# Group sums put together in memory, two groups of 11 gathered chunks to a step, table rows stored unit by unit

### Which function is being tuned?

```python
h = jnp.maximum(_layernorm(x, axis=-1), 0.0)          # x: 12500 x 128, f32
degs = segment_sum(ones, dst, N)                      # 200,000 edges, dst is sorted
norm = jnp.maximum(degs, 1.0) ** (-0.5)
edge_in = jnp.concatenate([h[dst], h[src]], axis=-1)
msg = (norm[src] * norm[dst])[:, None] * (edge_in @ W.T + b)
out = x + segment_sum(msg, dst, N)
```

### What does the change do?

1. The groups are 11 and 11, so a step takes 22 gathered chunks and 13 by a block: 44 steps, a rest of 11 chunks behind them, 991 gathered chunks in all.
2. The PSUM accumulator of three tiles is gone. The summed rows of a group are written by SyncE straight to their nodes' rows of a new array `sums` in memory, one DMA after the other. A node shared with the next group is carried over: one f32 matmul with a selection of a single column adds the one shared node to row 0 of the next sum. A block keeps one f32 placing matmul.
3. To finish a tile, SyncE loads x, the own rows and the rows of `sums`, all three per tile, once the turn's groups have been placed; x is updated where it was loaded.
4. The table is stored unit by unit (4 tiles), except for one of the seven passes, and no longer one whole pass at a time for the first five.
5. More checks of the input are made, on GpSimd and ScalarE; the one-hot matrix for placing shrinks from 384 to 128 columns and is made for blocks only.

```diff
-    STORES = [(FIRST_UNIT[i], FIRST_UNIT[i + 1]) for i in range(PASSES - 2)]
-    STORES += [(u, u + 1) for u in range(FIRST_UNIT[PASSES - 2], NU)]
+    STORES = [(u, u + 1) for u in range(FIRST_UNIT[3])] + [(FIRST_UNIT[3], FIRST_UNIT[4])]
+    STORES += [(u, u + 1) for u in range(FIRST_UNIT[4], NU)]
...
-    GS = (12, 11)
+    GS = (11, 11)
...
+    sums = nc.dram_tensor("sums", ((TILES + 2) * P, D + 1), f32, kind="Internal").ap()
...
@@ SyncE
-                for t in range(3):
-                    load_xz(t)
-                for t in range(TILES):
-                    r = rows_of(t)
-                    sp.wait_ge(out_ready, t + 1)
-                    sp.dma_start(out[t * P:t * P + r, :], o_st[t % 3][0:r, :]).then_inc(stored[t % 3], 16)
-                    if t + 3 < TILES:
-                        load_xz(t + 3)
+                sp.wait_ge(lists_done, 1)
+                def place_group(v):
+                    sp.wait_ge(row_ready, v + 1)
+                    first = sp.value_load(ev_i[0:1, v:v + 1], min_val=0, max_val=N - 1)
+                    if v:
+                        sp.wait_ge(placed, 16 * v)
+                    else:
+                        sp.wait_ge(zeroed, 48)
+                    sp.dma_start(sums[bass.ds(first, P), :], rows[v % 3][:, 0:D + 1]).then_inc(placed, 16)
...
+                for r in range(TURNS):
+                    for v in EVS_OF[r]:
+                        place_group(v)
+                    tiles = [t for v in EVS_OF[r] for t in DONE[v]]
+                    for t in tiles:
+                        load_own(t)
+                    if tiles:
+                        sp.wait_ge(placed, 16 * (EVS_OF[r][-1] + 1))
+                    for t in tiles:
+                        load_sums(t)
+                    for t in tiles:
+                        sp.wait_ge(out_ready, t + 1)
+                        sp.dma_start(out[t * P:t * P + rows_of(t), :], x_st[t % 3][0:rows_of(t), :]).then_inc(stored[t % 3], 16)
...
@@ VectorE: sum_parts keeps its three additions; the one-hot is made for blocks only
-                    V.tensor_scalar(OH2[v % 2][:, 0:n], NODES[:, 0:n], RB[:, v:v + 1], -float(t0 * P), ALU.subtract,
-                                    ALU.is_equal).then_inc(stage_ready, 1)
+                    if kind == "P":
+                        V.tensor_scalar(OH2, NODES[:, 0:P], RB[:, g:g + 1], None, ALU.is_equal).then_inc(stage_ready, 1)
+                def block_rows(v):
+                    dve.wait_ge(staged, EV[v][1] + 1)
+                    dve.wait_ge(placed, 16 * (v - 2))
+                    V.tensor_copy(rows[v % 3][:, 0:D + 1], STAGE[:, 0:D + 1]).then_inc(row_ready, 1)
+                def finish(t):
+                    dve.wait_ge(tile_loaded[t % 3], 48 * (t // 3 + 1))
...
-                        for n, v in enumerate(evs):
-                            if j == 3 + 2 * n:
-                                finish(v)
+                        for v in evs:
+                            if j == 4 and EV[v][0] == "P":
+                                block_rows(v)
+                            if j == 9:
+                                for t in DONE[v]:
+                                    finish(t)
...
@@ TensorE
-                    for t in range(t0, high_tile(c0, k) + 1):
-                        last = T.matmul(acc_slot(t), OH2[v % 2][:, (t - t0) * P:(t - t0 + 1) * P], rows[v % 2][:, 0:D + 1],
-                                        start=False, stop=False, skip_group_check=True)
+                def carry(v, bank):
+                    pe.wait_ge(row_ready, v + 1)
+                    return T.matmul(bank[0:1, 0:D + 1], sel[:, v:v + 1], rows[v % 3][:, 0:D + 1], start=False,
+                                    stop=(bank is STAGE), skip_group_check=True)
+                def stage_block(v):
+                    pe.wait_ge(stage_ready, EV[v][1] + 1)
+                    pe.wait_ge(p_summed, EV[v][1] + 1)
+                    T.matmul(STAGE[:, 0:D + 1], OH2, block_row[:, 0:D + 1], start=True, stop=False, skip_group_check=True)
+                    carry(v - 1, STAGE).then_inc(staged, 1)
...
-                        for n, v in enumerate(evs):
-                            if j == 2 + 2 * n:
-                                stage_group(v)
+                        for v in evs:
+                            if j == 2 and EV[v][0] == "P":
+                                stage_block(v)
+                            if j == 5 and r < len(RG) and v == evs[-1]:
+                                carry(v, RSUM).then_inc(carried, 1)
```

More of the change, by code:

```diff
@@ L57, in gnn_layer @@
     NU = len(UNITS)
-    STORES = [(FIRST_UNIT[i], FIRST_UNIT[i + 1]) for i in range(PASSES - 2)]
-    STORES += [(u, u + 1) for u in range(FIRST_UNIT[PASSES - 2], NU)]
+    STORES = [(u, u + 1) for u in range(FIRST_UNIT[3])] + [(FIRST_UNIT[3], FIRST_UNIT[4])]
+    STORES += [(u, u + 1) for u in range(FIRST_UNIT[4], NU)]
+    STORE_ENDS = [u9 for _, u9 in STORES]
     PASS_OF = [i for i in range(PASSES) for _ in range(FIRST_UNIT[i], FIRST_UNIT[i + 1])]
@@ L240, in gnn_layer @@
                       for i in range(2))
+        ahead_by = EX[:, o0 + S * (GP + 1):o0 + S * (GP + 1) + len(EV) - 1]
+        past = rel[:, S * GP:S * GP + CS + S * GATHERED]
         first_i, beyond = rel.bitcast(i32), rel[:, 0:S * GP].rearrange("p (s k) -> p s k", k=GP)
@@ L261, in gnn_layer @@
         IOTA = in_x(HI * 16 // 2).bitcast(f16).rearrange("p (h w) -> p h w", w=16)
[L262 to L266, removed]
+        rows = [in_x(ROW) for _ in range(3)]
+        block_row = in_x(ROW)
+        OH2 = in_x(P)
+        x_st = [in_x(D) for _ in range(3)]
         z_st = [in_x(D) for _ in range(3)]
-        o_st = [in_x(D) for _ in range(3)]
+        s_st = [in_x(ROW) for _ in range(3)]
+        hi_step = s_st[0][:, 0:HI]
         loP = in_x(S * GP)
@@ L273, in gnn_layer @@
         srci = sb("srci", [P, CH], i32)
-        RB = sb("RB", [P, len(EV)], f32)
+        RB = sb("RB", [P, S], f32)
+        evb = sb("evb", [P, len(EV)], f32)
+        sel = sb("sel", [P, len(EV) - 1], f32)
+        ev_i = sb("ev_i", [1, len(EV)], i32)
         off_i = sb("off_i", [P, S * GP], i32)
@@ L289, in gnn_layer @@
         limits = sb("limits", [P, 5], f32)
-        outside = sb("outside", [P, 10], f32)
+        outside = sb("outside", [P, 12], f32)
         flag = sb("flag", [1, 2], f32)
@@ L298, in gnn_layer @@
         ones = sb("ones", [1, P], f32)
-        zero_row = last_row[0:1, :]
         gcar = [0]
@@ L400, in gnn_layer @@
         landed = [sem(f"landed{i}") for i in range(SLOTS)]
-        acc_open = sem("acc_open")
+        row_ready = sem("row_ready")
+        carried = sem("carried")
+        zeros_ready = sem("zeros_ready")
+        zeroed = sem("zeroed")
+        placed = sem("placed")
         hots_ready = sem("hots_ready")
@@ L409, in gnn_layer @@
         dense_done = sem("dense_done")
-        r_summed = sem("r_summed")
         p_summed = sem("p_summed")
@@ L413, in gnn_layer @@
         staged = sem("staged")
-        acc_ready = sem("acc_ready")
         out_ready = sem("out_ready")
-        xz_loaded = [sem(f"xz_loaded{i}") for i in range(3)]
+        tile_loaded = [sem(f"tile_loaded{i}") for i in range(3)]
         stored = [sem(f"stored{i}") for i in range(3)]
@@ L429, in gnn_layer @@
         g_stored = sem("g_stored")
-        RSUM, ACC, DENSE0, DENSE1, BUILD0, BUILD1, BUILD2, NODES = banks
+        RSUM, STAGE, DENSE0, DENSE1, BUILD0, BUILD1, BUILD2, NODES = banks
         DENSE, BUILD = [DENSE0, DENSE1], [BUILD0, BUILD1, BUILD2]
@@ L460, in flag_value @@
             return eng.value_load(flag_i[0:1, 0:1], min_val=0, max_val=1)
-        def acc_slot(t):
-            return ACC[:, (t % 3) * (D + 1):(t % 3 + 1) * (D + 1)]
         def halves_of(u):
@@ L468, in gnn_layer @@
         in_steps = lambda a: a[:, CS:CT].rearrange("p (s k) -> p s k", k=K)
-        ACC_COUNT = [sum(1 for v in range(n) if DONE[v]) for n in range(len(EV) + 1)]
+        EV_OF_R = [v for v, e in enumerate(EV) if e[0] == "R"]
+        CARRIES_TO = [sum(1 for e in EV[1:v + 1] if e[0] == "R") for v in range(len(EV))]
+        assert len(TAIL) == 1 and EV[-1][0] == "R"
         block = ctx.enter_context(nc.Block())
@@ L505, in store_table @@
                 sp.dma_start(row_of(table3, t0, t9 - t0), H3[:, t0:t9, :]).then_inc(table_done, 16)
[L507 to L512, removed]
+            for u in range(NU + 1):
+                if u in FIRST_UNIT[1:PASSES - 1]:
+                    store_own(FIRST_UNIT.index(u) - 1)
+                for e in SPLITS[u]:
+                    if e - 1 in STORE_ENDS:
+                        store_table(STORE_ENDS.index(e - 1))
             for i in range(PASSES - 2, PASSES):
@@ L519, in _ @@
                 sp.wait_ge(own_back, 16 * (PASSES - A0_STORED))
-                def load_xz(t):
-                    r = rows_of(t)
-                    sp.dma_start(x_st[t % 3][0:r, :], x[t * P:t * P + r, :]).then_inc(xz_loaded[t % 3], 16)
```

(114 more changed lines are left out.)

### What did one profiled run look like?

The page is one execution under the profiler, slowest core; times in us unless marked ns, Lnnn a source line. Parts: engine busy times, 40 slices in busy tenths (PEclk is TensorE's granted clock), DMA queues, the critical chain, the costliest instruction groups (busy, mean ns, idle before and its releaser), DMA issues.

```text
span 1474.8 us, 28522 instructions
## 1 busy us (share of the span) xinstructions
PE 1386.2 (94%) x8366; PEld 826.2 (56%) x8366; DVE 930.4 (63%) x2005; ACT 919.2 (62%) x1857; POOL 1085.3 (74%) x1132
## 2 busy tenths in 40 slices
PE   6766699999999999999999999999999999999996
PEld 4655255555555555555555555555555555555553
DVE  8998756565666556565656565655666565656552
ACT  5558666666666666666666666666666666666650
POOL 5970677777777777777777777777777777777775
PEclk8888799999999999999999999999999999999998
DMA  9137433333333333333333333333333333333332
GB/s 223 50 109 206 147 90 87 93 94 94 92 94 88 98 89 93 88 91 97 92 88 95 93 93 95 88 98 90 92 89 95 93 88 93 93 93 92 95 88 72
DMA packets 117452, 145.21 MB, mean 98 GB/s; under 512 B 21276, under 2 KB 100140, under 8 KB 117102
## 3 DMA queue, kind: packets, MB, share of 16 engines
q0 software_dynamic: 48192, 99.79, 26.3%
q1 hardware_dynamic: 69104, 43.57, 10.5%
HBM read 120.72 MB, written 22.56 MB: 97 GB/s over the span
## 4 chain that ended last, share of the span: by engine, by line
PE 73%; DVE 13%; issue 4%; POOL 4%; DMA 4%; ACT 1%; ACTq 0%; POOLq 0%; DVEq 0%; SPq 0%
PE bank L1452 39%; PE bank L1443 19%; PE bank L1432 9%; PE bank L1463 5%; POOL XE L706 4%; DMA XE<-table,srci 3%; DVE HB L959 2%; DVE XE L1187 2%; DVE HB L948 1%; DVE XE L1207 1%; DVE XE L1010 1%; DVE HB L1015 1%; DVE XE L1004 1%; DVE XE L1172 1%; DVE XE L1202 1%
## 5 line engine op out<-in xcount | busy, mean ns | idle before, releaser
L706 POOL DMA_INDIRECT XE<-table,srci x1004 | 1003.0, 999 | 356.8 <-issue 264.3
L870 ACT CAST XE<-bank 128x462 f32 x1677 | 826.9, 571 | 457.9 <-PE bank L1443 456.6
L1452 PE MATMUL bank<-HB,XE 128*128 128x387 bf16 x4214 | 838.7, 327 | 1.1 <-ACT XE L870 1.1
L1452 PEld LDWEIGHTS bank<-HB,XE 128*128 128x128 bf16 x4214 | 408.7, 97 | 294.0 <-ACT XE L870 1.4
L1187 DVE TENSOR_SCALAR XE<-XE,rel 128x1372 bf16<-128x1372 f16 x559 | 322.2, 592 | 236.1 <-PE bank L1443 235.3
L1443 PE MATMUL bank<-XE 128*128 128x462 bf16 x1677 | 423.2, 358 | 11.0 <-DVE XE L1187 8.7
L1443 PEld LDWEIGHTS bank<-XE 128*128 128x128 bf16 x1677 | 162.2, 97 | 162.1 <-ACT XE L870 24.9
L1432 PE MATMUL bank<-XE 128*128 128x387 bf16 x1004 | 214.4, 328 | 16.7 <-DMA XE<-table,srci 15.1
L1201 DVE COPY XE<-bank 128x129 f32<-128x129 f32 x131 | 38.0, 290 | 252.8 <-PE bank L1432 252.8
L1432 PEld LDWEIGHTS bank<-XE 128*128 128x128 bf16 x1004 | 97.4, 97 | 96.3 <-DMA XE<-table,srci 29.4
L1172 DVE TENSOR_TENSOR XE<-bank,rel 128x1408 bf16<-128x1408 f32 (+1 forms) x88 | 146.8, 1668 | 0.0
(11 more groups left out here) (158 smaller groups left out, 449.2 us busy)
## 6 DMA issues: line engine op xcount, KB each, us to landing
XE<-table,srci POOLq DMA_INDIRECT x1004
x_st<-in_x SPq DMA_DIRECT2D x97, 64.0 KB
XE<-own_rows SPq DMA_DIRECT2D x97, 64.0 KB
out_nodes<-XE SPq DMA_DIRECT2D x97, 64.0 KB
table<-HB SPq DMA_DIRECT2D x4, 1358.0 KB, 9.7
XE<-in_x SPq DMA_DIRECT2D x6, 896.0 KB, 10.9
own_rows<-XE SPq DMA_DIRECT2D x5, 896.0 KB, 3.8
table<-HB SPq DMA_DIRECT2D x6, 388.0 KB, 6.4
```

Of the source, the lines that this page charges most:

```text
L706: pool.indirect_dma_start(G[:, n % SLOTS, :], None, table3[:, :], bass.IndirectOffsetOnAxis(ap=srci[:, c0 + j:c0 + j + 1], axis=0)).then_i ...
L870: A_.copy(A[s % 2][:, h0:h1, bass.ds(column, W14)], BUILD[i][:, 0:(h1 - h0) * W14].rearrange("p (h w) -> p h w", w=W14)).then_inc(counts_m ...
L1452: last = T.matmul(DENSE[s % 2][:, 0:3 * (D + 1)], A[s % 2][:, h, 0:P], H3[:, h, 0:3 * (D + 1)], start=(h == 0), stop=(h == HI - 1), skip_g ...
```

### How long did it take before?

| What | Value |
|---|---|
| device time, median of 3 | 1477.06 us (1474.84 to 1477.16) |
| profiled execution, device time | 1476.62 us |
| span of its records | 1474.8 us |
| PE busy | 1386.2 us, 94% |
| POOL busy | 1085.3 us, 74% |
| DVE busy | 930.4 us, 63% |
| ACT busy | 919.2 us, 62% |
| 300 to 1400 us: PE busy, POOL busy | 1085.65 us, 842.73 us |
| bytes moved by DMA | 145.21 MB |

### What happened to the run time?

The edit saved 0.51% of the run time.

| | Before | After |
|---|---|---|
| device time, median of 6 runs | 1477.11 us | 1469.56 us |
| ratio after / before | | 0.9949, 95% interval 0.9937 to 0.9961 |
| span of the profiled execution | 1474.8 us | 1468.4 us |

The kernel became 7.5 us faster, less than half of what was forecast. The rows of after that answer to the earlier trace rows are the groups from 300 to 1400 us: line, engine, operation and count, then busy us, mean ns of one, and idle time before with what ended it.

The account below looks back on a forecast made before the run. GpSimd, issuing gathers without pause, and TensorE, 98.7% busy, were taken to bound the kernel side by side, GpSimd still setting the pace afterwards. 1477 - 17 - 3 + 4 = 1461 us; predicted 1460 us, range 1447 to 1474.

Parts of the forecast that it names:

- The gathers: In the steps: 13 gathers fewer at 1.303 us each, 17 us less, with GpSimd still setting the pace.
- The price of the f32 matmuls: On TensorE in each step: some 15.5 f32 placing records become 8, at 0.145 us each, 1.1 us less.
- The start: Before the first gather: table stored earlier, unit by unit, so a shorter store queue, about 3 us gained.
- The end: After the last gather's issue: the trip of the last sums to memory and back adds about 4 us.
- The strongest way to the other side: In 89 turns: the chain through memory holds TensorE 0.4 us each, 36 us lost, about 1497 us; slower 0.10.

### Why was the prediction right in direction and wrong in size?

- **What the time is made of (main cause).** Before, two engines needed nearly the same time for a step: GpSimd, which issues the gathers, 23 x 1.303 = 30.0 us, with no pause between gathers longer than 0.32 us, and TensorE, 98.7% busy from 300 to 1400 us, hardly 0.4 us less. Either half of the change lifts one of them only. With the groups of 11 and 11 alone in the kernel before, TensorE held the step at 29.52 us, there was one step more, and the kernel was 0.77% slower (ratio 1.0077). With the whole change except that the groups stayed at 12 and 11, GpSimd held the step at 29.66 us; that is less than the 29.86 us before, but a longer start and end took back more, and the kernel was 0.28% slower (1.0028). Together the step fell to 28.87 us, and 44 such steps with a longer start are 0.51% faster (0.9949). In the profiled executions the stretch of the steps lost 12.9 us, and the start gave 5.6 us and the end 0.9 us back.

- **The gathers: forecast -17 us, measured -12.6 us.** The prediction took 13 gathers fewer at 1.303 us each and let GpSimd go on setting the pace, at 28.7 us a step, with TensorE just under it at 28.3 us. From the first gather to the issue of the last the time fell only from 1307.73 to 1295.16 us, and the engine was the wrong one. TensorE sets the pace of the changed kernel, at 28.87 us: from 300 to 1400 us it was busy for 1100.00 us, and GpSimd now pauses for up to 1.8 us, where before its longest pause of this kind was the bare 0.3 us of an issue (us in total, times, longest; before, then after):

```profile
POOL XE L706 <- issue: 264.3, 867, 0.3
```

```profile
POOL XE L753 <- issue: 277.9, 905, 1.8
```

  With two carry matmuls of each step left out, so that a part of the shared nodes' sums is missing, the step fell to 28.07 us and the kernel ran 28 us faster, which it could not if TensorE had room. That the term came within 5 us is in part luck: without its pauses GpSimd would need 0.990 + 0.305 = 1.295 us a gather, 28.5 us a step (an estimate from the mean gather and the bare issue of the changed kernel), so it was faster than forecast, and TensorE was slower.

- **The price of the f32 matmuls: mis-sized.** The prediction took half of the records away at 0.145 us each, 1.1 us a step. Between the two kernels with groups of 11 and 11, one with its sums in PSUM and one in memory, the step differs by 29.52 - 28.87 = 0.65 us. A part of that is waiting and no matmul: with the sums in PSUM TensorE stood idle for 6.1 us from 300 to 1400 us, 0.16 us a step, until VectorE had cleared a tile of the accumulator (that kernel's f32 matmuls).

```profile
L1463 PE MATMUL bank<-XE 128*128 128x129 f32 x596 | 86.4, 277 | 6.7 <-DVE bank L1225 6.1
```

  The reason is in the timeline of TensorE: before, placing matmuls stood in rows of two or three; here three, six records,

```profile
865.48 0.82 PE L1452 MATMUL bank<-HB,XE 128*128 128x387 bf16 x4
866.14 0.83 PE L1463 MATMUL bank<-XE 128*128 128x129 f32 x6
866.81 0.66 PE L1452 MATMUL bank<-HB,XE 128*128 128x387 bf16 x3
```

  that is 866.81 - 866.14 = 0.67 us for three, 0.22 us each; after, two of a step's three carries stand alone between bf16 matmuls:

```profile
854.86 0.82 PE L1501 MATMUL bank<-HB,XE 128*128 128x387 bf16 x4
855.61 0.38 PE L1509 MATMUL bank<-XE,sel 128*1 128x129 f32 x2
855.92 0.67 PE L1501 MATMUL bank<-HB,XE 128*128 128x387 bf16 x3
```

  Four bf16 matmuls start some 0.165 us apart (0.66 us for the four in the rows of before), so the next could have started at 855.52 us; it started at 855.92 us, 0.40 us later. The kernel without these carries gives the same: its step is 0.80 us shorter for two. The third carry follows the block's placing matmul (L1516):

```profile
850.91 0.38 PE L1516 MATMUL bank<-XE 128*128 128x129 f32 x2
851.22 0.38 PE L1509 MATMUL bank<-XE,sel 128*1 128x129 f32 x2
851.54 0.50 PE L1501 MATMUL bank<-HB,XE 128*128 128x387 bf16 x2
```

  Here 851.54 - 850.91 = 0.63 us pass for two f32 matmuls. If the placing matmul costs 0.22 us as before, 0.41 us are left for the carry (an estimate), so the carry is as dear here, and standing alone between bf16 matmuls is not what makes it so. Whether it is its single column or the wait for the summed row that the program puts ahead of it is not shown. The weight loads show the gap (PEld, the same timeline):

```profile
855.61 0.09 PEld L1509 LDWEIGHTS bank<-XE,sel 128*1 128x1 f32 x2 [0.32 <-issue]
855.92 0.28 PEld L1501 LDWEIGHTS bank<-HB,XE 128*128 128x128 bf16 x3 [0.23 <-issue]
```

  The load of the single column waits 0.32 us and the load behind it 0.23 us, where the bf16 loads around them show no idle time. The Trainium skill, FP8 and Floating Point Precision (TensorE Precision Notes), says that true FP32 takes four passes through the array; the matmuls in a row agree (4 x 129 columns against 387 in 0.165 us gives 0.22 us), the carry costs nearly twice that.

- **The start: forecast -3 us, measured +5.2 us on the first gather and +5.6 us on TensorE's first multiplication with the table. This is the step that failed.** The span fell 9.6 us short of the forecast (-16 against -6.4 us): 8.2 us of it by the start, 4.4 us by the gathers, while the end gave 3.0 us back. Two things were wrong in the start. The stores were not worth 3 us: with the table stored as before the changed kernel had a ratio of 0.9956 against 0.9949, no difference, and TensorE reached its first gathered chunk without a wait. And the prediction counted no cost for the added checks and lists, though the diff puts them on GpSimd ahead of the rows of the third pass: ScalarE waited 6.26 us there in place of 1.42 us, and the first multiplication with the table came at 183.8 us in place of 178.2 us. With the checks and their arithmetic left out and the list of first nodes made behind the signal to ScalarE it came at 180.4 us, with the list made later still at 179.1 us. That last kernel took 1465.7 us, 3.2 us less than the changed kernel with the table stored as before, which ran beside it on the same chip and kept checks and list, and the runs of the two do not overlap. So about 3 of the 5.6 us are the checks and the list. The rest is open: the mark itself differed by 2.6 us between kernels that keep both.

- **The end: forecast +4 us, measured +1.0 us** from the issue of the last gather to the end of the span (12.6 us before, 13.6 us after). The trip of the last sums through memory was priced too high for this ending; with groups of 12 and 11, where two trips follow one another, 20 us passed there.

- **The strongest way to the other side did not come.** The trip of sums through memory holds nothing up in the steps: TensorE shows no idle time before its matmuls from 300 to 1400 us, though VectorE waited there for loaded sums 38 times, for 2.4 us at most.

### What carries over to other kernels?

Where two engines limit a loop within about a per cent, relieve both in one change and measure each half: here either alone took no more than 0.34 us off the step, the two together 1.0 us, and each half alone made the kernel slower. Price work added to the preamble by the engine that others wait for there, small operations and checks too, and keep it behind that engine's signal. Do not price a new kind of matmul by the mean record of the old kind: the carry of one column cost 0.40 us where two records at the old mean make 0.29 us, and a step fell by 0.65 us where 1.1 us was forecast.

### What did the runs show of the hardware that was not expected?

- One f32 matmul of a single stationary column and 129 moving ones, with the program's wait for its operand ahead of it, cost TensorE 0.40 us between bf16 matmuls; three with 128 columns in a row took 0.67 us. Fewer columns did not make it cheap.
- GpSimd's time for a gather is not one fixed price, even where it never waits: 1.303 us in the kernel before, 1.296 us with groups of 12 and 11 and sums in memory, 1.278 us without the carry (998, 992 and 974 ns for the operation, 0.305 us between). What lengthens the operation was not tried.
